# Reordering the work around the last attention unit of a fused two-layer kernel

## The edit

Nothing is added to the computation; operations change their place in their engines' order. In the start phase the value projection 3 goes before projections 5 and 6, and DVE computes residues 3 and 4 earlier. The first row copy of the last unit's maxima is issued by SP before the attention move. Turns, logits, the exponential and the sort stand at earlier key tiles of the last unit. GpSimd's two subtractions for `d_lo` move behind the last chunk's low halves; the addition of unit NU-3's attention goes behind the first low halves, and the last unit's gating goes between the scatters. The last chunk's turn, logits and statistics stand one shared piece later on every engine.

```diff
--- before.py
+++ after.py
@@ -65,7 +65,7 @@
 K_DONE = 10
 
 EARLY_V = 3
-FILL = [("i", 5), ("i", 6), ("v", 3), ("i", 7), ("v", 4), ("i", 8), ("v", 5), ("i", 9),
+FILL = [("v", 3), ("i", 5), ("i", 6), ("i", 7), ("v", 4), ("i", 8), ("v", 5), ("i", 9),
         ("i", 10), ("v", 6), ("i", 11), ("i", 12), ("v", 7), ("i", 13), ("i", 14), ("i", 15),
         ("row", 1), ("columns", 0), ("row", 2), ("row", 0)]
 FILL_PARTS = [(f, part) for f in range(len(FILL)) for part in range(2)]
@@ -519,9 +519,9 @@
                     sp.wait_ge(sc_ps, G * MT * (NU - NG + 1))
                     sp.wait_ge(gu_in, 16 * len(GU_PIECES))
                     load_down(ffw_in[2])
-            move_attention(NU - 3)
             sp.wait_ge(nm_s, NU)
             store_max(NG - 1)
+            move_attention(NU - 3)
             move_attention(NU - 2)
             move_attention(NU - 1)
 
@@ -839,21 +839,18 @@
             def beside_last_but_one(t):
                 if t == 15:
                     turn1(0, 0)
+                    turn1(0, 1)
 
             def beside_last(t):
-                if t == 0:
-                    turn1(0, 1)
+                if t in (0, 1):
+                    turn1(1, t)
                 if t in (2, 3):
-                    turn1(1, t - 2)
-                if t == 4:
-                    logits(0, 2, 0)
-                if t in (5, 6):
-                    turn1(2, t - 5)
-                if t == 7:
-                    logits(1, 2, 32)
-                if t == 9:
+                    turn1(2, t - 2)
+                if t in (3, 4):
+                    logits(t - 3, 2, 32 * (t - 3))
+                if t == 6:
                     logits(2, 2, 64)
-                if t == 14:
+                if t == 12:
                     sort(0)
 
             unit(NU - 2, 2, 1, beside=beside_last_but_one)
@@ -906,11 +903,11 @@
                 weigh(NG - 1, MT - 1, half)
             hidden((sg_hi, sg_lo), 0, 1).then_inc(g_ps, 1)
             def beside_shared(n):
-                if n in (4, 5):
-                    if n == 5:
+                if n in (5, 6):
+                    if n == 6:
                         pe.wait_ge(h_full_s, KT * (NC - 1) + 1)
-                    turn(ln(1, NC - 1), n - 4, 5, tokens_of_chunk(NC - 1))
-                if n == 7:
+                    turn(ln(1, NC - 1), n - 5, 5, tokens_of_chunk(NC - 1))
+                if n == 8:
                     pe.wait_ge(h_full_s, KT * NC)
                     logits(NC - 1, 5, 0)
 
@@ -1248,7 +1245,7 @@
             act.reg_load(undo_router, undo[0:1, OF_ROUTER:OF_ROUTER + 1].bitcast(I32))
             act.reg_load(undo_experts, undo[0:1, OF_EXPERTS:OF_EXPERTS + 1].bitcast(I32))
             unit(NU - 2, False, 1)
-            unit(NU - 1, False, 0, exps={11: 0}, banks=(4, 5, 6, 3))
+            unit(NU - 1, False, 0, exps={8: 0}, banks=(4, 5, 6, 3))
 
             for n in range(ST * NC):
                 c, s = divmod(n, ST)
@@ -1262,12 +1259,12 @@
                 if n >= 2:
                     act.wait_ge(hid_used, n - 1)
                 nc.scalar.activation(hid_hi[0:rows, n % 2, :], hid[0:rows, n % 2, :], ACT.Copy).then_inc(hid_hi_s, 1)
-                if n in (4, 5):
-                    ft = n - 4
+                if n in (5, 6):
+                    ft = n - 5
                     act.wait_ge(tr_ps, KT * ln(1, NC - 1) + ft + 1)
                     nc.scalar.activation(hT_hi[:, NC - 1, ft, :], ps[:, 5, :], ACT.Identity, scale=mcol[0][:, 8 + ft:9 + ft],
                                          bias=mcol[0][:, 6 + ft:7 + ft]).then_inc(h_hi_s, 1)
-                if n == 7:
+                if n == 8:
                     router_exp(1)
 
             def input_rounded(i):
@@ -1480,6 +1477,7 @@
             modulate(2)
             normalise(0, 3)
             modulate(3)
+            residue(3)
 
             def reduce_pair(i, p, n):
                 dve.wait_ge(mx_ps, n + 1)
@@ -1532,8 +1530,8 @@
             for s, i in enumerate(FIRST_ORDER):
                 for p in range(2):
                     reduce_pair(i, p, 2 * s + p)
-                if s < EASY - 3:
-                    residue(3 + s)
+                    if s == 0 and p == 0:
+                        residue(EASY - 1)
             negative_max(0)
             dve.wait_ge(bias0, 1)
             turn_max(0)
@@ -1670,9 +1668,10 @@
                     statistics(1, t - 11)
 
             unit(NU - 2, False, 1, beside=beside_last_but_one)
-            for c in range(NC - 1):
-                normalise(1, c)
+            normalise(1, 0)
+            normalise(1, 1)
             both_halves(0)
+            normalise(1, 2)
             leave_output(NU - 2)
             invert_sums(NU - 2)
             both_halves(1)
@@ -1700,16 +1699,16 @@
                     add_shared(n // ST - 1)
 
             def beside_shared(n):
-                if n == 2:
+                if n == 3:
                     dve.wait_ge(att_s, NU)
                     statistics(1, NC - 1)
-                if n == 3:
+                if n == 4:
                     normalise(1, NC - 1)
-                if n in (4, 5):
-                    halves(NC - 1, n - 4, 5)
-                if n == 7:
+                if n in (5, 6):
+                    halves(NC - 1, n - 5, 5)
+                if n == 8:
                     router_logits(1, 5)
-                if n == 8:
+                if n == 9:
                     router_ranks(1)
 
             for n in range(ST * NC):
@@ -2326,12 +2325,14 @@
             for u in range(NU - 1):
                 if u == NU - 2:
                     input_rest(0)
+                    add_attention(NU - 3)
+                    pool.wait_ge(att_s, NU - 2)
                 gate_attention(u)
                 if u == NU - 2:
+                    input_rest(1)
+                    input_rest(2)
                     tokens_by_row(0)
-                    input_rest(1)
                     tokens_by_row(1)
-                    input_rest(2)
                 if u == 0:
                     zeros()
                     residual(7, TPC * 3 - 1)
@@ -2362,10 +2363,9 @@
                     store_max(u + 2)
                 if u == NU - 3:
                     deviation(1, 0, NC - 1)
-                add_attention(u)
-                if u == NU - 3:
-                    down_low(0)
-                pool.wait_ge(att_s, u + 1)
+                if u != NU - 3:
+                    add_attention(u)
+                    pool.wait_ge(att_s, u + 1)
                 if u == 1:
                     residual(NT - 1, NT)
                 if u == 9:
@@ -2375,8 +2375,6 @@
                 if u == NU - 4:
                     down_gated()
             tokens_by_row(2)
-            down_low(1)
-            gate_attention(NU - 1)
 
             def place(part, tiles):
 
@@ -2389,12 +2387,14 @@
                             x_slots[part], bass.IndirectOffsetOnAxis(ap=slots[:, PARTS[part][0] + t, k:k + 1], axis=0),
                             h_tm[part][:, t, :], None).then_inc(placed[part], 16)
 
-            place(0, range(0, 5))
+            place(0, range(0, 7))
+            gate_attention(NU - 1)
+            place(0, range(7, PARTS[0][1]))
             add_attention(NU - 1)
-            place(0, range(5, 8))
             deviation(1, NC - 1)
-            place(0, range(8, PARTS[0][1]))
             input_rest(NC - 1)
+            for half in range(2):
+                down_low(half)
             tokens_by_row(NC - 1)
             place(1, range(PARTS[1][1]))
```

## The program it belongs to

```python
h = _layernorm(x) * (1 + ca) + sa
x = x + ga * _L0_attn_ref(h, ...)        # 16 heads of 16: softmax(q k^T / 4) v + h
h = _layernorm(x) * (1 + cb) + sb
logits = h @ router_w.T                  # 8 experts
topk_w, topk_idx = top_k(softmax(logits), 2)
moe_out = sum over experts: ce * (silu(h @ gw) * (h @ uw)) @ dw
shared = (silu(h @ s_gate_w + s_gate_b) * (h @ s_up_w + s_up_b)) @ s_down_w + s_down_b
x = x + gb * (moe_out + shared)
```

## Baseline

| what | us |
|---|---|
| time, median of 3 runs (lowest to highest) | 984.47 (982.92 to 988.91) |
| profiled execution: time, span | 985.74, 983.9 |
| PE busy in the span | 895.1 (91%) |
| DVE busy | 826.3 (84%) |
| ACT busy | 672.2 (68%) |
| POOL busy | 464.8 (47%) |
| last unit's first turn starts | 691.20 |
| slots of the first 12 token tiles begin to be written | 734.76 |
| first scatter starts | 739.15 |
| turn of the last chunk starts | 763.17 |
| the routed experts' first matmul starts | 799.01 |

### One profiled run, no edit

One profiled execution on the slowest core, in us unless ns is written; L12 is line 12 of the kernel. 1 busy time (PEld: TensorE's weight loads), 2 busy tenths in 40 slices (PEclk: granted clock), 3 DMA queues, 4 the chain that ended last, 5 costly groups with the idle time before them and its releaser, 6 DMA issues.

```text
span 983.9 us, 22324 instructions
## 1 busy us (share of the span) xinstructions
PE 895.1 (91%) x7816; PEld 388.9 (40%) x7816; DVE 826.3 (84%) x1132; ACT 672.2 (68%) x1303; POOL 464.8 (47%) x620
## 2 busy tenths in 40 slices
PE   8799999999999999998999999998896999998866
PEld 7333222232232232322322322322333777775655
DVE  6679799999999999999999999998553565756883
ACT  1232699898898898998988988988582444553312
POOL 3333688381220274653732575148657603145562
PEclk9899799999999999999999999999798899998988
DMA  8256000006101101101011122130003135444221
GB/s 198 66 112 123 20 10 7 9 8 195 33 7 34 33 7 33 33 9 31 7 36 31 36 64 62 36 71 7 6 2 91 65 94 161 133 127 143 76 74 55
DMA packets 93329, 57.74 MB, mean 59 GB/s; under 512 B 51479, under 2 KB 88183, under 8 KB 93239
## 3 DMA queue, kind: packets, MB, share of 16 engines
q1 hardware_dynamic: 81798, 43.06, 17.3%
q0 software_dynamic: 7552, 11.35, 3.7%
q10 hardware_dynamic: 3888, 2.06, 1.0%
HBM read 28.64 MB, written 22.54 MB: 52 GB/s over the span
## 4 chain that ended last, share of the span: by engine, by line
PE 55%; ACT 16%; issue 11%; DVE 9%; POOL 5%; DMA 2%; ACTq 1%; SPq 0%; POOLq 0%; DVEq 0%
PE ps L759 17%; ACT prob L1236 16%; PE ps L702 9%; PE ps L728 8%; PE ps L951 4%; PE ps L611 3%; PE ps L975 2%; PE ps L873 2%; POOL x_slots L2388 2%; PE ps L894 1%; PE ps L622 1%; DVE x L1800 1%; DVE bn_st L1370 1%; PE ps L796 1%; DVE xh L1390 1%
## 5 line engine op out<-in xcount | busy, mean ns | idle before, releaser
L1488 DVE TENSOR_REDUCE mxp<-ps 128x2 f32<-128x1024 f32 x512 | 597.9, 1216 | 24.9 <-PE ps L702 23.9
L1236 ACT ACTIVATE prob<-ps 128x512 f32<-128x512 f32 x1024 | 552.8, 595 | 76.0 <-PE ps L728 41.2
L759 PE MATMUL ps<-prob,vp 128*32 128x256 f32 x4096 | 330.3, 395 | 26.2 <-ACT prob L1236 10.9
L702 PE MATMUL ps<-kst,qst 48*128 48x512 f16 x1024 | 200.9, 389 | 2.8 <-DMA qst<-nmp 1.3
L728 PE MATMUL ps<-qst,kst 50*128 50x512 f16 x1024 | 199.6, 382 | 3.9 <-ACT prob L1236 3.9
L759 PEld LDWEIGHTS ps<-prob,vp 128*32 128x32 f32 x4096 | 81.4, 108 | 191.4 <-ACT prob L1236 104.9
L702 PEld LDWEIGHTS ps<-kst,qst 48*128 48x128 f16 x1024 | 49.1, 93 | 226.0 <-issue 171.4
L728 PEld LDWEIGHTS ps<-qst,kst 50*128 50x128 f16 x1024 | 88.8, 94 | 47.0 <-ACT prob L1236 17.3
L2142 POOL TENSOR_TENSOR att_u<-o_x,rec 128x256 f32<-128x256 f32 x16 | 9.9, 621 | 146.5 <-DVE rec L1512 146.4
L2119 POOL DMA_DIRECT2D qst<-nmp x120 | 62.3, 527 | 4.5 <-POOL nmp L2091 4.5
L2088 POOL TENSOR_SCALAR nms<-nmT 128x32 f32<-128x32 f32 x16 | 4.6, 290 | 113.0 <-DVE nmT L1499 102.8
(11 more groups left out here) (327 smaller groups left out, 1182.3 us busy)
## 6 DMA issues: line engine op xcount, KB each, us to landing
xg<-x_slots SPq DMA_DIRECT2D x46, 128.0 KB, 2.2
y_slots<-ysb SPq DMA_DIRECT2D x46, 128.0 KB
x_slots<-zero SPq DMA_DIRECT2D x10, 512.0 KB, 3.9
att_t<-att_u SPq DMA_DIRECT2D x256, 8.0 KB
qst<-q_parts SPq DMA_DIRECT2D x90, 32.0 KB, 1.9
gu_raw<-gu_stage POOLq DMA_DIRECT2D x4, 704.0 KB, 3.6
kst<-k_parts SPq DMA_DIRECT2D x18, 128.0 KB, 5.3
qst<-nmp SPq DMA_DIRECT2D x130, 0.5 KB
```

Source lines behind the costliest of these rows:

```text
L702: last = nc.tensor.matmul(ps[:, 2 * p + b, :], qst[rows, g, a, P * j:P * (j + 1)], kst[rows, GP * g + a, CH * m:CH * (m + 1)], start=True, ...
L759: last = nc.tensor.matmul(ps[VW * k:VW * (k + 1), 7, own], vp[:, g, t, k, :], prob[:, t % 2, k, own], start=t == 0 and half == 0, stop=t = ...
L1236: nc.scalar.activation(prob[:, t % 2, k, :], ps[:, banks[(G * t + k) % len(banks)], :], ACT.Exp, scale=exp_scale).then_inc(p_s, 1)
L1488: nc.vector.tensor_reduce(own, ps[:, 2 * p:2 * p + 2, :], AX.X, ALU.max).then_inc(mx_read, 1)
```

## A guess before measuring

The prediction placed the time in three stretches with TensorE waits: the start, the last attention unit and the shared expert. It took 984.5 - 5.5 (start) - 5 (last unit with shared expert) = 974 us, range 967 to 981.

## On the chip

Change in run time: -0.28%.

The changed kernel takes 981.57 us (median of 19 runs, 977.46 to 983.87), the kernel before 983.75 us beside it. The ratio is 0.9972, 95% interval 0.9958 to 0.9985: faster by 0.28%, or 2.7 us by the ratio, where 974 us had been forecast. The profiled execution took 983.87 us (span 982.1 us), 2.3 us above the median; that of the kernel before lies 2.0 us above its own (985.74 against 983.75).

A forecast was written before the change was run, and what follows sets the result against it.

The forecast's parts named there:

- The start: Start phase: TensorE's two waits of 2.99 and 2.07 us go, with perhaps some slow clock; 5.5 us gained.
- The last unit's beginning: Last attention unit: moving d_lo's subtraction away from DVE's normalising brings the first turn some 4.5 us earlier.
- the way to the slower side: GpSimd's row products and DVE's ranks hold each other up, and the late gate delays the last chunk; near 990 us.
- The gate: Shared expert: gate behind 14 scatters (18 us), scattering about 10 us earlier, deviation perhaps 3 us earlier.
- d_lo beside the shared pieces: Shared expert: both d_lo halves (9.1 us) and row products beside DVE's router and shared steps; 2 us lost.
- this stretch: Last attention unit and shared expert together, up to the routed experts: 5 us gained.

## Looking back

### Why the prediction was wrong

The direction was right, the size was not: 10.5 us of gain were forecast (984.5 to 974 us), and 2.7 us were measured (ratio 0.9972).

**Main cause.** The change is two changes of opposite sign. The start part alone (the reordered fill pieces and residues) takes 977.0 us, ratio 0.9922, a gain of 7.7 us. All that it does around the last attention unit takes 4.9 us of that back (0.9972 / 0.9922 = 1.0050). In the traces of these two kernels the whole change has the reciprocal of the last unit's sums 1.7 us earlier, but then needs 70.5 us to the first matmul of the routed experts, where the start part alone needs 62.7 us. Two new delays make up this loss. The gating of the last unit's output stands behind 14 scatters and starts 10.65 us after its input. And the two d_lo subtractions lengthen the way from the last chunk's turn to the experts by 7.9 us (39.69 us, and 31.83 us without them).

With the gate after six scatters, and the addition and statistics behind it moved forward too, the way from the reciprocal to the experts is 6.2 us shorter (64.3 us), and the kernel takes 974.5 us, ratio 0.9887. Without d_lo that way is 7.8 us shorter (62.7 us), with both 12.0 us (58.5 us): the two delays overlap by some 2 us. But d_lo has to be computed somewhere, and with d_lo put back to its old places the kernel takes 982.0 us, ratio 0.9975, no better than the change. So the gate's place is the part of the loss that a run won back. The 974.5 us are not shown to beat the start part alone: the intervals (0.9863 to 0.9912 and 0.9907 to 0.9937) just touch, and unit 0 began 1.7 us earlier in the profile of the faster one, although both have the same start phase. From unit 0 to the experts the two need 692.0 and 693.3 us. With the gate mended, the rest of the change about breaks even.

**The start: right in kind, too small.** The prediction counted 5.5 us for two waits of 2.99 and 2.07 us and a part of the low clock behind them. The waits went, the granted clock from 38.68 to 57 us rose from 0.72 to 1.00, and the start part alone measured 7.7 us. TensorE had waited 5 us and then, from 46 to 57 us, worked at a granted clock of 0.63. Here the idle spell cost its own length and the slow work behind it.

**The last unit's beginning: right, but it did not last.** The prediction said that the first turn would come 4.5 us earlier once d_lo no longer stood beside DVE's normalising. The wait fell from 5.06 to 0.39 us, and the turn comes 3.9 us earlier than in the kernel with the start part alone (677.75 against 681.62). At the end of the unit only 1.7 us are left (727.18 against 728.85). TensorE's first matmul that weighs values waits 3.37 us for the output's transpose, in place of 2.02 in the kernel before: DVE computes without a gap from 676.3 us, with the third chunk's normalising (2.35 us) just ahead of that transpose. The routing steps brought forward now meet GpSimd's row products: two of DVE's comparisons take 3.12 and 3.00 us in place of 0.95 and 0.96, and the sort waits 1.94 us in place of 0.57. The prediction named this collision, but only as the way to the slower side and not as a term of the sum. Scattering was to start about 10 us earlier on top of the start's gain, and it did, by 10.9 us (719.88 against 730.82). Only 7.0 us of that are the slots' (719.41 against 726.43); the other 3.9 us come from the gate, which no longer stands in front of the scatters.

**The gate: the step that failed.** The prediction worked out that 14 scatters would stand ahead of the gate for 18 us, and still had the deviation (the last chunk's statistics) come 3 us earlier. Against the kernel with the start part alone it came 2.9 us later (755.08 against 752.23). Its premises held: scattering started 10.9 us earlier, and the 14 scatters took 18.2 us (719.88 to 738.08). The conclusion did not follow from them. In the kernel before, the gate starts at 737.52 us, 1.6 us before the first scatter. Scatters from 10 us earlier (729.2) and 18 us of them put the gate at 747.2, 9.6 us later. The scatters taken out from between gate and deviation give back about 6 us: that way takes 17.0 us in the changed kernel (738.08 to 755.08) and 23.1 us before (737.52 to 760.57). That leaves the deviation some 3.5 us later, near what was measured, and not 3 us earlier. GpSimd's timeline of the kernel before has the two ends of that way:

```profile
737.52 0.66 POOL L2142 TENSOR_TENSOR att_u<-o_x,rec 128x256 f32<-128x256 f32 x1 [11.14 <-DVE rec L1512]
...
760.57 1.05 POOL L2029 TENSOR_TENSOR rs<-veps,m 128x4 f32<-128x4 f32 x1
```

**d_lo beside the shared pieces: mis-sized.** The term was 2 us; it measured 7.9 us. The prediction had seen that one operation of 0.40 us took 4.58 us beside d_lo, and did not carry that to `hid_lo`, the low half of the shared expert's hidden values, which the next down projection reads. Two of these took 4.72 and 3.60 us in place of 0.69, and one router step 1.91 in place of 0.19 us. TensorE was then busy for only 3.30 of the 6.40 us up to 786.7 us, and from there to the experts at 797.7 us the granted clock was 0.73. Without d_lo it was 1.00 over the last 10 us before the experts.

Each of these two terms was off by 5.9 us. Overlapping in part, they cover the 9.9 us between the 5 us of gain forecast for this stretch and the 4.9 us lost.

DVE and GpSimd held each other up for the whole of an instruction here. The Trainium skill, page "SBUF — State Buffer", section "Who interferes with whom", says that a DVE instruction with two SBUF inputs contends with a GpSimd instruction that reads SBUF, that the ports they share are an exclusive lock, and that reductions never contend on this chip. The traces agree: `hid_lo` (two SBUF inputs) ran 4.72 us beside d_lo, while `hid`, which takes one of its inputs from PSUM, kept its 0.74 us beside the second d_lo. A reduction of an SBUF tensor took 0.25 us inside a row product of 2.36 us (704.42 us, within 704.03 to 706.39), and the product of two SBUF tensors 0.5 us behind it took 1.53 us and ended at 706.50, as the row product did.

### What to carry to other kernels

When a long GpSimd operation is moved off one DVE chain, look for the DVE operations beside its new place that read two SBUF tensors, and charge each of them with what is left of the GpSimd instruction. Here neither place was free: the whole took 981.6 us with d_lo at the new place and 982.0 us with d_lo at the old ones.

An operation that others wait for (here the gate, with a move by DMA, an addition and statistics behind it) should be issued when its input comes, and so should what follows on it. Put the bulk work of the same queue behind it, sized by the time until that input arrives: six scatters filled that time here, 14 overran it by 10.65 us. Count the whole chain: with the gate 13.5 us earlier the statistics came only 7.5 us earlier, as 16 scatters in place of 10 stood between them.

Test the parts of a compound change apart: here one part alone was worth nearly three times the whole (7.7 against 2.7 us).

### What the runs showed of the hardware

- An idle spell of TensorE cost twice here: in the kernel before, the granted clock was 1.00 up to the end of the first of two waits (together 5.06 us) in the start phase, 0.71 from there to the second and 0.63 for the 11 us from 46 to 57 us. Without the waits it was 1.00 over the whole stretch (38.68 to 57 us), and unit 0's first score came 8.2 us earlier with the start part alone (98.29 against 106.46) and 8.4 us earlier in the changed kernel (98.06).
- The blocking works both ways: beside DVE's comparisons GpSimd's row products took 2.97 and 2.96 us, where they took 2.36 us with DVE idle (696.8 to 701.6 us).
- Cutting GpSimd's 9.49 us of work into eight instructions made it 10.83 us long, and made DVE's longest `hid_lo` 1.62 us in place of 4.72 us. The whole kernel took 978.6 against 981.6 us; the intervals of the two ratios (0.9928 to 0.9960 and 0.9958 to 0.9985) just touch.
